# Pairwise products of 32 features: stores from the tenth on in equal small pieces, with a bound on the pairs under way

## The edit

From the tenth store on, the stores of both tiles are pieces of 21 or 22 pairs. The cuts of the first tile are at 7, 18, 31, 46, 61, 75, 90, 106, and then 18 pieces; the second tile is 23 pieces. From the tenth store on, SyncE issues a store only when it and those issued before it that haven't been seen to land come to 44 pairs at most.

```diff
-PAIR_CUTS = ((7, 18, 31, 46, 61, 75), ())
-FEATURE_CUTS = ((3, 4, 5, 6, 8, 11, 15, 20), (3, 8))
-TAIL_PIECES = 8
-TAIL_PAIRS = 22
-IN_FLIGHT = 2
+PAIR_CUTS = ((7, 18, 31, 46, 61, 75, 90, 106), ())
+PIECE = 22
+IN_FLIGHT = 2 * PIECE
 
 def store_cuts(t, F):
 
-    before = [i * (2 * F - 1 - i) // 2 for i in range(F)]
-    kind = min(t, len(PAIR_CUTS) - 1)
-    tail = [before[-1] - n * TAIL_PAIRS for n in range(TAIL_PIECES, 0, -1)] if kind else []
-    return [0, *PAIR_CUTS[kind], *(before[i] for i in FEATURE_CUTS[kind]), *tail, before[-1]]
+    pairs = F * (F - 1) // 2
+    cuts = [0, *PAIR_CUTS[min(t, len(PAIR_CUTS) - 1)]]
+    pieces = -(-(pairs - cuts[-1]) // PIECE)
+    rest = pairs - cuts[-1]
+    return cuts + [cuts[-1] + rest * n // pieces for n in range(1, pieces + 1)]
...
-            for t in range(TILES):
-                for c in range(len(chunks[t])):
-
-                    sp.wait_ge(chunk_ready, chunks_before[t] + c + 1)
-                    if t == TILES - 1 and c > len(chunks[t]) - TAIL_PIECES:
-
-                        sp.wait_ge(stored[t][c - IN_FLIGHT], 16)
-                    q = slice(cuts[t][c], cuts[t][c + 1])
-                    sp.dma_start(out_tiles[t, :, q, :], products[:, q, :]).then_inc(stored[t][c], 16)
+            issued = [(t, c) for t in range(TILES) for c in range(len(chunks[t]))]
+            sizes = [cuts[t][c + 1] - cuts[t][c] for t, c in issued]
+            landed = 0
+            for n, (t, c) in enumerate(issued):
+
+                sp.wait_ge(chunk_ready, n + 1)
+                while n > len(PAIR_CUTS[0]) and sum(sizes[landed:n + 1]) > IN_FLIGHT:
+
+                    tile, chunk = issued[landed]
+                    sp.wait_ge(stored[tile][chunk], 16)
+                    landed += 1
+                q = slice(cuts[t][c], cuts[t][c + 1])
+                sp.dma_start(out_tiles[t, :, q, :], products[:, q, :]).then_inc(stored[t][c], 16)
```

## The computation

```python
def reference(x, W):                      # x (2048, 32, 64) f32, W (64, 64) f32
    i_idx, j_idx = jnp.triu_indices(32, k=1)
    xw = jnp.einsum('bfe,ed->bfd', x, W)
    return xw[:, i_idx, :] * x[:, j_idx, :]   # (2048, 496, 64) f32
```

## Baseline

| | before |
|---|---|
| time, median of 3 runs | 105.13 us (105.0 to 105.64) |
| the profiled execution's own time | 105.4 us |
| its span, slowest core (all cores) | 103.6 us (102.9 to 103.6) |
| VectorE (DVE) busy | 71.3 us, 69% of the span |
| TensorE (PE) busy | 24.1 us |
| ScalarE (ACT) busy | 11.6 us |
| DMA, mean over the span | 335 GB/s |
| written to HBM | 32.51 MB |

### Profiler output for the unedited kernel

One profiled execution on the slowest core, in us unless ns is written; L12 is line 12 of the kernel. 1 busy time (PEld: TensorE's weight loads), 2 busy tenths in 40 slices (PEclk: granted clock), 3 DMA queues, 4 the chain that ended last, 5 costly groups with the idle time before them and its releaser, 6 DMA issues.

```text
span 103.6 us, 522 instructions; the slowest of 8 cores (102.9 to 103.6 us)
## 1 busy us (share of the span) xinstructions
PE 24.1 (23%) x160; PEld 20.0 (19%) x160; DVE 71.3 (69%) x73; ACT 11.6 (11%) x29; POOL 0.7 (1%) x6
## 2 busy tenths in 40 slices
PE   0489999999900000000000000000000000000000
PEld 0267888888900000000000000000000000000000
DVE  0059999999999999999999999999990000000000
ACT  4134433444220000000000000000000000000000
POOL 2000000000000000000000000000000000000000
DMA  2999999999999999999999999899999981879894
GB/s 73 307 319 344 412 395 360 333 351 374 361 368 339 368 358 348 375 353 326 376 364 366 347 409 335 304 398 334 328 398 326 345 279 53 350 317 422 317 365 183
DMA packets 4178, 34.66 MB, mean 335 GB/s; under 512 B 464, under 2 KB 592, under 8 KB 3024
## 3 DMA queue, kind: packets, MB, share of 16 engines
q1 hardware_dynamic: 4176, 34.64, 93.4%
HBM read 2.13 MB, written 32.51 MB: 334 GB/s over the span
## 4 chain that ended last, share of the span: by engine, by line
DVE 59%; DMA 15%; SPq 0%; issue 0%; DVEq 0%
DVE products L257 59%; DMA out<-products 9%; DMA W_x_sb<-x 6%; SPq L143 0%; DVEq L91 0%
## 5 line engine op out<-in xcount | busy, mean ns | idle before, releaser
L257 DVE TENSOR_TENSOR products<-xw_sb,x_sb 128x64 f32<-128x64 f32 (+23 forms) x38 | 35.8, 1022 | 0.0
L257 DVE TENSOR_TENSOR products<-xw_sb,W_x_sb 128x896 f32<-128x896 f32 (+27 forms) x30 | 31.1, 1118 | 0.0
L190 PE MATMUL xw_ps<-W_x_sb,xT_sb 64*128 64x64 f32 x124 | 15.4, 424 | 0.0
L190 PEld LDWEIGHTS xw_ps<-W_x_sb,xT_sb 64*128 64x128 f32 x124 | 13.9, 324 | 2.6 <-issue 2.3
L257 DVE TENSOR_TENSOR products<-xw_first,W_x_sb 128x960 f32<-128x960 f32 (+3 forms) x5 | 4.6, 965 | 6.4 <-PE xw_first L190 5.3
L220 ACT COPY xw_sb<-xw_ps 128x256 f32<-128x256 f32 (+2 forms) x18 | 5.3, 346 | 9.6 <-PE xw_ps L190 9.6
L213 ACT COPY xT_sb<-xT_ps 128x512 f32<-128x512 f32 (+2 forms) x10 | 5.0, 501 | 7.3 <-PE xT_ps L176 7.3
L176 PE MATMUL xT_ps<-identity,W_x_sb 128*128 128x128 f32 x16 | 4.7, 434 | 4.1 <-DMA W_x_sb<-W_x 3.7
L176 PE MATMUL xT_ps<-identity,x_sb 128*128 128x128 f32 x16 | 4.5, 431 | 0.0
L176 PEld LDWEIGHTS xT_ps<-identity,W_x_sb 128*128 128x128 f32 x16 | 2.8, 213 | 4.6 <-issue 3.7
L176 PEld LDWEIGHTS xT_ps<-identity,x_sb 128*128 128x128 f32 x16 | 2.9, 216 | 0.5
## 6 DMA issues: line engine op xcount, KB each, us to landing
out<-products SPq DMA_DIRECT2D x8, 704.0 KB, 4.0
out<-products SPq DMA_DIRECT2D x2, 2112.0 KB, 14.1
out<-products SPq DMA_DIRECT2D x1, 4160.0 KB, 21.9
out<-products SPq DMA_DIRECT2D x1, 3200.0 KB, 23.3
out<-products SPq DMA_DIRECT2D x1, 2880.0 KB, 18.5
out<-products SPq DMA_DIRECT2D x1, 2368.0 KB, 13.6
out<-products SPq DMA_DIRECT2D x1, 2240.0 KB, 15.1
out<-products SPq DMA_DIRECT2D x1, 1568.0 KB, 10.4
```

What stands on the lines that cost most here:

```text
L190: done = nc.tensor.matmul(to, xT_sb[s % 2][rows, m, :], W_sb[rows, :], start=True, stop=True)
L257: last = nc.vector.tensor_tensor(products[:, place:place + n, :], one.to_broadcast([LANES, n, E]), x_sb[t][:, j:j + n, :], ALU.mult)
```

## Timing with the edit

Run time went up by 1.5%.

The changed kernel takes 106.94 us (median of 4 runs, 106.88 to 107.01), the kernel before 105.38 us in the runs beside it: a ratio of 1.0146, 95% interval 1.0114 to 1.0177. The profiled execution took 107.01 us, its span on the slowest core is 105.2 us, and the spans of the eight cores run from 102.9 to 105.2 us.

A forecast was written before the change was run, and what follows sets the result against it. The prediction took the writing of the products at 360 GB/s to bound the kernel. Taking away a 2.1 us gap, with start and last landing unchanged, gave 105.13 - 2.1 = 103.0 us, range 101.9 to 104.9.

The forecast's parts named there:

- Stores bound the kernel, and VectorE has room: 10 to 80 us: product stores bound, DMA share 1.02 at 360 GB/s; VectorE's 71.3 us end by about 78 us.
- The gap near 85 us is lost transfer time that can be won back: 80 to 90 us: engines not kept full; shortfall 3.2 us on core 0, 1.7 us on core 3, removed by small stores.
- forecast gain: Gap of 80 to 90 us taken away at a value between the two cores' values: 2.1 us.
- Two pieces under way hold the rate: Some 85 us instead of 12: two pieces keep engines full, as in the tail, 2.0 us each, 364 GB/s.
- The strongest way to the other side: Over 75 us stragglers idle engines, 345 GB/s for 360, costing 3.3 us: 106.3 us; slower by over 1% had chance 0.11.
- More and smaller operations cost nothing: VectorE's product operations: more and smaller ones cost nothing, as VectorE has over 20 us of room.

The follow-up runs named there:

- put by hand into the tail of the kernel before: Kernel before with 96 already met waits (48 records) between the second tile's first and second store, load at 92 to 94 us: 106.39 us, ratio 1.0028.
- the added waits: Kernel before with 48 already met waits between the second tile's first and second store, no second load on queue 14: 106.31 us, ratio 1.0048.
- the pieces with the short program: Changed kernel's pieces, bound for the last seven stores alone, SyncE cut to 65 records by fewer waits and a shared semaphore: 106.57 us, ratio 1.0064.

## Looking back

### Why the prediction was wrong

The kernel took 106.94 us where 103.0 us was predicted, with a range of 101.9 to 104.9. The prediction had four steps.

**Stores bound the kernel, and VectorE has room: right.** VectorE's work grew from 71.3 to 73.5 us and still ended near 80 us of 105.

**The gap near 85 us is lost transfer time that can be won back, 1.7 to 3.2 us by core: this step failed, and the whole forecast gain with it.** In the kernel before, stores are issued far ahead, and the 16 DMA engines drift apart: on core 0 the last engine's share lands 3 us behind the middle one's from 32 us on. The other 15 had moved their bytes early, and in the gap they had run out of queued stores and waited for the late one. A dip behind a lead isn't a loss of the same size. The change filled the dip on core 0, 328 GB/s in place of 204 from 84 to 90 us, and by 90 us a core had still moved less than before, 30.09 MB in place of 30.39 (mean over the cores). Two runs say the same. Letting one more piece out ahead of the gap, 44 pairs queued in place of 22, put 0.25 MB more into it on core 0 and left the time as it was, ratio 0.9993 (0.9962 to 1.0024); as the mean core gained only 0.11 MB, a few tenths of a us may hide in this interval, but not 2.1 us. With the changed kernel's bound at 66 pairs the gap was gone, 353 GB/s from 84 to 90 us on core 6, and the time was 106.42 us, still over the 105.35 us of the kernel before beside it.

**Two pieces under way hold the rate: half right, and only for a quiet stretch.** The tail of the kernel before gave 2.0 us for a piece of 22 pairs, and the bounded stores after the change also land every 2.0 us between the pauses. What the tail of 12 us couldn't show are the onset and the pauses. Where the bound sets in, near 20 us, the queue has to drain first: by 25 us a core has moved 0.37 MB less than in the kernel before, which is most of the 0.50 MB that it is behind at 80 us (means over the cores). After that, with at most 44 pairs under way, a delay of a single engine stops the other 15. All eight cores have an interval of 3.1 to 3.8 us in place of 2.0 between two landings at 83 to 85 us, right behind a program load of 8,192 bytes, and 0.6 to 1.4 us of it are still missing two landings later. Most of them have a shorter one between 42 and 49 us, behind another such load. With a bound of 66 pairs the pause at 83 us is gone from the trace and the ratio is 1.0093 (1.0060 to 1.0126) in place of 1.0146 (1.0114 to 1.0177).

The strongest way to the other side was 345 GB/s from stragglers and 106.3 us, at a chance of 0.11. Its time was near and so was its rate, 343 GB/s on core 0 from 10 to 80 us, but not its cause: it still took the gap as won, and without the bound, with the engines as full as before, the kernel is no faster. The nearness of the number is luck.

**More and smaller operations cost nothing: this step failed too.** It was priced for VectorE alone, and what more and smaller stores cost was put at nothing. The bound isn't needed for the loss: the same pieces without it, but for the last seven stores, take 106.99 us, ratio 1.0148 (1.0096 to 1.0199), though their engines are as full as before. The packets of 5.4 to 5.6 KB in place of 5.6 to 33 KB, together with 23 more stores, cost 0.64% (0.28 to 1.0) even where SyncE's program is kept short. And the longer program, 111 records of SyncE in the trace in place of 46 (95 in the pieces without the bound), brings a second program load of 8,192 bytes, which came when SyncE had 77 to 79 records behind it.

**The main cause of the 1.46%** is thus the cutting into small pieces, with all that it brings, and not the bound: the pieces without the bound measure the same 1.48%. Of this, 0.64% is shown to be there with a short program of SyncE, and a rate of the full stretch that is 0.3 to 0.8% lower on each of three chips accounts for about half of it. Why smaller packets or more stores lower the rate, and which of the two does, was not tested.

The other 0.8% goes with the longer program, as far as it is there at all: the intervals with the long and the short program touch, 1.0096 and 1.0100. In the changed kernel its second load is followed by the pause at 83 us, and in the pieces without the bound by a late engine in the tail, with one interval of 2.9 to 4.0 us between landings on each core, where the last 88 pairs take 8.9 us in place of 8.1. The packet records tie the late engine to the load: on all eight cores of the changed kernel its first store packet starts within 4 ns of the load's end. That the load costs the kernel the 0.8% is argued from this and not shown: put by hand into the tail of the kernel before it gave only 0.28% (0.01 to 0.55), no more than the added waits gave without it (0.48%), and put back into the pieces with the short program it took them from 1.0064 to 1.0089, with overlapping intervals. In those traces it made an engine late by about 1 us, not by 2.

**That the bound adds nothing to this** hides two sides of it. Mean over the cores, 716 of the 992 pairs have landed in full by 77.5 us after the change and by 78.6 us before it, so aligned engines did bring 1.1 us. The next 100 pairs take 10.3 us in place of 8.6, and the last 176 take 16.1 us in place of 15.6. At 2.0 us for a piece 100 pairs would take 9.3 us, so 1.0 us of the first of these is the pause; the rest of it is that the kernel before catches up there. A looser bound gives up the alignment: with 66 pairs the last engine ended 1.1 to 1.5 us behind the middle one, with 44 pairs 0.1 to 0.3 us.

### What to carry to other kernels

Before a dip in the DMA rate is counted as a gain, look whether the engines had a lead: compare the first, the middle and the last of the 16 landings of the store ahead of it, and price the dip by when the last one lands. A tight bound on what is under way turns a delay of one DMA engine into a delay of all of them, so it wants a margin for the worst one, not for the average round trip. A loose one covers the delay and leaves an engine late at the end. Neither kernel was as fast here as the one before, which bounds its tail alone. And every store and wait lengthens the issuing engine's program; see whether the queue that loads programs gains a packet, and what it falls on.

### What the runs showed of the hardware

- The 16 engines that share a transfer drift apart when stores are queued far ahead: on core 0 of the kernel before, the last landing is 2.9 us behind the middle one at 32 us and 2.9 to 3.9 us until 88 us. With 44 pairs under way all 16 landings of a piece on the slowest core mostly lie within 0.2 to 0.8 us. With 66 they don't come into line: the last one is 1.1 to 1.5 us behind the middle one at the end.
- Small pieces don't slow the single packet when little is queued: over 25 to 80 us, mean over the cores, a busy engine moves 24.1 bytes per ns in the changed kernel, at a share of 0.91, and 21.5 with the same pieces without the bound, at 1.02. Both come to 351.5 GB/s; the kernel before to 354 GB/s. So the sum didn't follow the number of busy engines; that its limit lies behind them is a guess.
- A program load can cost a DMA engine more than its own packet. In the changed kernel the packet took 0.4 to 1.6 us and the engine moved no store for 1.4 to 2.1 us; with the load put by hand into the kernel before the packet's time, 0.3 to 1.4 us, was all.
- The second program load on queue 14 came when SyncE's trace had 77 to 79 records, in every kernel that had so many (at 85 where the added waits ran through within some 4 us), and not at all with 46, 65 or 70. The Trainium skill tells of such loads ("Runtime: NRT & Kernel Launch", "Instruction fetch mechanics") as refills in blocks of 16 KiB whose cost is mostly hidden. The loads on queue 14 here are 8,192 bytes each, only the one on queue 8 near 20 us has 16,384. As to the cost the runs are on both sides: put by hand into the tail of the kernel before, the load went with no more than 0.28%, and in the changed kernel all eight cores paused behind it.
